# Order of the small TensorE stages, the place of gamma's spread, and tables padded to 128 rows, in a spectral filter

**Trace summary.** One profiled execution on the slowest core, in us unless ns is written; L12 is line 12 of the kernel. 1 busy time (PEld: TensorE's weight loads), 2 busy tenths in 40 slices (PEclk: granted clock), 3 DMA queues, 4 the chain that ended last, 5 costly groups with the idle time before them and its releaser, 6 DMA issues.

```text
span 1866.9 us, 35859 instructions
## 1 busy us (share of the span) xinstructions
PE 1736.8 (93%) x14658; PEld 1201.3 (64%) x14658; DVE 1008.4 (54%) x2204; ACT 597.3 (32%) x1017; POOL 751.4 (40%) x516
## 2 busy tenths in 40 slices
PE   4779999999999999999999999999999999999995
PEld 1356666676666666676666766667666676666664
DVE  0045674456744676446753468445674468644442
ACT  1333333333233322333323333333323332232221
POOL 0003334443444334344344344443444444455555
PEclk8979999999999999999999999999999999999998
DMA  9984888888887888878797888888888676777763
GB/s 363 379 307 160 323 299 319 285 320 283 324 311 281 310 298 314 319 276 316 292 324 267 300 312 327 306 291 306 302 323 314 245 248 231 264 271 271 273 218 120
DMA packets 149400, 540.91 MB, mean 290 GB/s; under 512 B 17382, under 2 KB 17645, under 8 KB 149238
## 3 DMA queue, kind: packets, MB, share of 16 engines
q1 hardware_dynamic: 112374, 404.39, 61.8%
q0 software_dynamic: 36864, 134.23, 18.3%
HBM read 404.34 MB, written 134.22 MB: 288 GB/s over the span
## 4 chain that ended last, share of the span: by engine, by line
PE 80%; DMA 9%; ACT 3%; SPq 3%; DVE 2%; POOL 1%; issue 1%; DVEq 0%; POOLq 0%
PE ps L459 46%; PE ps L488 7%; PE ps L476 7%; PE ps L509 6%; PE ps L419 4%; DMA xn<-in_xn 4%; DMA out<-res 3%; PE ps L558 3%; ACT zs L661 2%; DMA res<-in_xm 1%; PE ps L614 1%; SPq L345 1%; POOL res L397 1%; DVE res L971 1%; PE ps L446 1%
## 5 line engine op out<-in xcount | busy, mean ns | idle before, releaser
L397 POOL TENSOR_TENSOR res<-res,zs 128x1024 f32<-128x1024 f32 x256 | 604.8, 2362 | 1026.6 <-DVE zs L958 1023.8
L459 PE MATMUL ps<-wrt_sb,xc 128*128 128x256 f32 x4096 | 1003.8, 391 | 0.0
L459 PEld LDWEIGHTS ps<-wrt_sb,xc 128*128 128x128 f32 x4096 | 751.4, 192 | 222.4 <-issue 107.5
L958 DVE SCALAR_TENSOR_TENSOR zs<-zs,wt,ps 128x256 f32<-128x256 f32 x1024 | 412.5, 476 | 470.3 <-PE ps L488 470.3
L661 ACT ACTIVATE zs<-ps 128x512 f32<-128x512 f32 x512 | 305.5, 597 | 792.8 <-PE ps L459 792.8
L971 DVE TENSOR_TENSOR res<-res,ps 128x512 f32<-128x512 f32 x512 | 317.3, 681 | 239.5 <-PE ps L509 177.2
L400 POOL DMA_DIRECT2D out<-res x256 | 146.4, 572 | 80.8 <-POOL res L397 65.0
L476 PE MATMUL ps<-zs,kn 128*8 128x256 f32 x2048 | 137.1, 386 | 38.8 <-ACT zs L661 38.4
L509 PEld LDWEIGHTS ps<-comb_sb,turned 32*128 32x128 f32 x4096 | 125.9, 186 | 43.9 <-issue 34.1
L509 PE MATMUL ps<-comb_sb,turned 32*128 32x128 f32 x4096 | 150.2, 283 | 1.8 <-DVE res L971 0.9
L488 PE MATMUL ps<-dsb,expand_sb 8*128 8x256 f32 x2048 | 146.6, 400 | 3.7 <-issue 2.3
(11 more groups left out here) (122 smaller groups left out, 680.7 us busy)
## 6 DMA issues: line engine op xcount, KB each, us to landing
xc<-in_xc SPq DMA_DIRECT2D x256, 512.0 KB, 4.8
res<-in_xm SPq DMA_DIRECT2D x256, 512.0 KB, 4.4
out<-res POOLq DMA_DIRECT2D x256, 512.0 KB, 4.6
xn<-in_xn SPq DMA_DIRECT2D x224, 512.0 KB, 6.6
res<-in_xn SPq DMA_DIRECT2D x32, 512.0 KB, 13.6
comb_sb<-in_comb SPq DMA_DIRECT2D x1, 256.0 KB
wrt_sb<-in_wrt SPq DMA_DIRECT2D x1, 256.0 KB
wrg_sb<-in_wrg SPq DMA_DIRECT2D x1, 256.0 KB
```

What stands on the lines that cost most here:

```text
L397: nc.gpsimd.tensor_tensor(v, v, zs[:, t % ZS, :, :], ALU.add).then_inc(r_add, 1)
L459: last = mm(ps[:, pair, C * i:C * (i + 1)], xc[:, t % XS, h, P * n:P * (n + 1)], wrt_sb[:, h, :], start=(h == 0), stop=(h == CH - 1))
L958: stt(v, v, wt[:, b % 2, n:n + 1], ps[:, 2 + j, C * e:C * (e + 1)], ALU.mult, ALU.add).then_inc(y_set, 1)
```

**Timings so far.**

| | before |
|---|---|
| time, median of 3 | 1869.75 us (1861.37 to 1875.84) |
| the profiled execution: its time, its span | 1868.63 us, 1866.9 us |
| TensorE matmul busy | 1736.8 us (93%) |
| TensorE weight load busy | 1201.3 us (64%) |
| VectorE busy | 1008.4 us (54%) |
| GpSimd busy | 751.4 us (40%) |
| ScalarE busy | 597.3 us (32%) |
| granted TensorE clock, mean | 0.976 of full speed |
| DMA | 540.91 MB, mean 290 GB/s |
| chain that ended last | TensorE 80%, DMA 9%, ScalarE 3%, SyncE's queue 3%, VectorE 2% |

**Computes.**

```python
xf = fftshift(fft2(x, norm='ortho'))                       # x: 8 images, 256 channels, 128 x 128
mag = abs(xf).mean(axis=1)                                 # over channels
center = mag[:, 61:68, 61:68].reshape(8, 49)
params = relu(center @ w1 + b1) @ w2 + b2                  # three numbers for each image
kern = _aniso_kernels(params)                              # a normalised 7 x 7 Gaussian for each image
real_f, imag_f = conv(xf.real, kern), conv(xf.imag, kern)  # same kernel for all channels, zero padding 3
rr, ii = einsum('bchw,oc->bohw', real_f, wr), einsum('bchw,oc->bohw', imag_f, wr)
return ifft2(ifftshift(complex(rr, ii)), norm='ortho').real + x
```

**Change tried.** The slot numbers of the small stages are new, and so are the slots in which the loads of a front group are issued. In TensorE's order gamma's spread moves from behind the third product of a unit to behind the fourth; in VectorE's order `gamma_add` moves behind the third slot of the unit. `fold`, `spread_m`, `ks2` and `kap` have 128 rows, of which the added ones are zero, where they had 39 or 49; the matmuls that read them (`AT_WKN`, `AT_KN`, `AT_INIT`) contract over 128 rows. One more memset clears `kap`.

```diff
--- before.py
+++ after.py
@@ -84,23 +84,27 @@
 ROUNDS = term_rounds()
 
 
-AT_SPEC, AT_FREQ, AT_HID, AT_PAR, AT_EPS, AT_EPST, AT_TAB, AT_WKN, AT_KN, AT_KAP = 0, 1, 8, 12, 16, 18, 23, 25, 26, 30
-AT_BT = {2: 0, 4: 1, 6: 2, 10: 3}
-AT_BM = {3: 0, 5: 1, 7: 2, 11: 3}
-AT_INIT = {37: 0, 41: 1, 43: 2, 47: 3}
-AT_RAW = {14: 0, 19: 1, 27: 2, 33: 3, 39: 4, 45: 5, 52: 6, 58: 7}
-AT_TURN = {15: 0, 20: 1, 28: 2, 34: 3, 40: 4, 46: 5, 53: 6, 59: 7}
-AT_LOAD = {7 * g + 2 * i: (g, i) for g in range(FG) for i in range(4)}
-AT_ROUND = {25 + i // 2: range(i, i + 2) for i in range(0, len(TERMS), 2)}
+
+
+AT_SPEC, AT_FREQ, AT_HID, AT_PAR, AT_EPS, AT_EPST, AT_TAB, AT_WKN, AT_KN, AT_KAP = 3, 4, 12, 16, 19, 20, 28, 32, 33, 36
+AT_BT = {0: 0, 5: 1, 8: 2, 10: 3}
+AT_BM = {1: 0, 6: 1, 9: 2, 11: 3}
+AT_INIT = {42: 0, 45: 1, 46: 2, 48: 3}
+AT_RAW = {15: 0, 23: 1, 27: 2, 35: 3, 43: 4, 47: 5, 55: 6, 59: 7}
+AT_TURN = {18: 0, 24: 1, 30: 2, 37: 3, 44: 4, 50: 5, 56: 6, 60: 7}
+LOAD_SLOTS = [0, 2, 4, 6, 8, 10, 12, 14, 16, 18, 20, 22, 24, 26, 28, 30, 32, 34, 35, 37, 38, 39, 41, 42, 44, 46, 47, 49,
+              50, 52, 53, 54]
+AT_LOAD = {s: divmod(i, 4) for i, s in enumerate(LOAD_SLOTS)}
+AT_ROUND = {30 + i // 2: range(i, i + 2) for i in range(0, len(TERMS), 2)}
 FLAT = [t for now in ROUNDS for t in now]
-AT_PAD = {49: 0, 52: 1, 54: 2, 57: 3}
-AT_GT = {51: 0, 54: 1, 56: 2, 61: 3}
-
-AT_TOTAL, AT_MAG, AT_CENTRE, AT_RAD, AT_HALF, AT_LAM, AT_EXPO, AT_EXP, AT_NORM, AT_CMAP = 3, 5, 6, 15, 16, 18, 19, 21, 22, 24
-
-FIRST_RAW = {5: 0, 8: 1, 11: 2, 13: 3, 15: 4, 17: 5, 19: 6, 22: 7}
-FIRST_TURN = {10: 0, 12: 1, 14: 2, 16: 3, 18: 4, 20: 5, 23: 6, 25: 7}
-FIRST_MIX = {32: 0, 40: 1, 50: 2, 58: 3}
+AT_PAD = {51: 0, 52: 1, 55: 2, 58: 3}
+AT_GT = {52: 0, 54: 1, 57: 2, 61: 3}
+
+AT_TOTAL, AT_MAG, AT_CENTRE, AT_RAD, AT_HALF, AT_LAM, AT_EXPO, AT_EXP, AT_NORM, AT_CMAP = 5, 6, 7, 19, 20, 22, 23, 25, 26, 29
+
+FIRST_RAW = {6: 0, 9: 1, 12: 2, 14: 3, 17: 4, 19: 5, 21: 6, 25: 7}
+FIRST_TURN = {11: 0, 13: 1, 15: 2, 18: 3, 20: 4, 22: 5, 26: 6, 28: 7}
+FIRST_MIX = {34: 0, 40: 1, 51: 2, 58: 3}
 
 
 def a_order():
@@ -179,12 +183,12 @@
         for aa, bb in ((a, b), (KS - 1 - a, KS - 1 - b)) if b != R else ():
             t = np.einsum("rp,sq->pqrs", v[aa], v[bb]).real
             corner[:, i, :] += t.reshape(49, 49)
-    fold = np.zeros((32 + KS, NR, P))
+    fold = np.zeros((P, NR, P))
     for row, s, part, j, p in TERMS:
         fold[32 * part + j + R, row, :] += -s / P * nyq[:, p]
-    spread_m = np.zeros((NR, NR, NR, P))
+    spread_m = np.zeros((P, NR, P))
     for r in range(NR):
-        spread_m[r, :, r, :] = nyq.T
+        spread_m[NR * r:NR * (r + 1), r, :] = nyq.T
     expand = np.zeros((4, 32, P))
     expand[:, :NR, :] = nyq.T
     comb = np.zeros((4, 4, 8, H // CN, CN, 4))
@@ -214,7 +218,7 @@
     return {
         "proj": f32(proj), "waves_m": f32(waves_m), "gather": f32(gather), "freq": f32(freq), "trig": f32(trig),
         "grid": f32(np.stack([xx, yy], 1)), "corner": f32(corner), "ident": f32(np.eye(P)),
-        "fold": f32(fold), "spread_m": f32(spread_m.reshape(NR * NR, NR, P)),
+        "fold": f32(fold), "spread_m": f32(spread_m),
         "expand": f32(expand.reshape(P, P)),
         "comb": f32(comb.reshape(P, H // CN, CN * 4)),
     }
@@ -248,8 +252,8 @@
         grid = sb("grid_sb", [P, 2, 63])
         corner = sb("corner_sb", [49, len(CORNER_PAIRS), 49])
         ident = sb("ident_sb", [P, P])
-        fold = sb("fold_sb", [32 + KS, NR, P])
-        spread_m = sb("spread_m_sb", [NR * NR, NR, P])
+        fold = sb("fold_sb", [P, NR, P])
+        spread_m = sb("spread_m_sb", [P, NR, P])
         expand = sb("expand_sb", [P, P])
         comb = sb("comb_sb", [P, H // CN, CN * 4])
         wrt_sb = sb("wrt_sb", [P, CH, C])
@@ -268,10 +272,10 @@
         hid_rep = sb("hid_rep", [32, P])
         g1, g2, g3, g4 = (sb(f"g{i}", [P, 63]) for i in range(1, 5))
         kern = sb("kern", [P, 63])
-        ks2 = sb("ks2", [32 + KS, P])
+        ks2 = sb("ks2", [P, P])
         cmap = sb("cmap", [49, 49])
         eps_t = sb("eps_t", [49, C])
-        kap = sb("kap", [49, C])
+        kap = sb("kap", [P, C])
 
         ptab = kap[0:KS, :].rearrange("p (t m) -> p t m", t=2)
 
@@ -319,7 +323,7 @@
                   (spread_m, tab["spread_m"]), (expand, tab["expand"]), (comb, tab["comb"]),
                   (wrt_sb, wrt), (wrg_sb, wrg), (w1a_sb, w1a), (w1b_sb, w1b), (b1_sb, b1), (w2_sb, w2), (b2_sb, b2)]
         CONST_READY = 16 * len(consts)
-        MEMSETS = 4
+        MEMSETS = 5
 
         at_a = a_order()
 
@@ -645,11 +649,11 @@
                 slot(p, s + 1)
                 if 2 * u >= EARLY:
                     mix(2 * u + 1, 0)
-                if u >= -GLAG:
-                    gamma_spread(u)
                 slot(p, s + 2)
                 if 2 * u >= EARLY:
                     mix(2 * u + 1, 1)
+                if u >= -GLAG:
+                    gamma_spread(u)
                 slot(p, s + 3)
                 if u >= 0:
                     project(u)
@@ -746,7 +750,7 @@
                          ps[:, A, :].rearrange("p (r n) -> p r n", r=4)).then_inc(a_read, 1)
                 if s == AT_KAP:
                     bank_full("kap", q)
-                    copy(kap[:], ps[0:49, A, 0:C]).then_inc(a_read, 1)
+                    copy(kap[0:49, :], ps[0:49, A, 0:C]).then_inc(a_read, 1)
                 if s in AT_PAD:
                     v = AT_PAD[s]
                     act.wait_ge(gamma_done, q + 1)
@@ -812,6 +816,7 @@
             nc.vector.memset(bmix[:, NR * C:8 * C], 0.0).then_inc(const_set, 1)
             nc.vector.memset(kn8[:], 0.0).then_inc(const_set, 1)
             nc.vector.memset(ks2[:], 0.0).then_inc(const_set, 1)
+            nc.vector.memset(kap[:], 0.0).then_inc(const_set, 1)
             dve.wait_ge(const_in, CONST_READY)
             dve.wait_ge(const_set, MEMSETS)
 
@@ -1004,10 +1009,10 @@
                     weigh(u - 1)
                 slot(p, s)
                 slot(p, s + 1)
+                slot(p, s + 2)
                 if u >= -GLAG:
                     for i in range(4):
                         gamma_add(u, i)
-                slot(p, s + 2)
                 slot(p, s + 3)
             weigh(NB * UNITS - 1)
```

**Estimate beforehand.** The prediction took TensorE, busy 93% of the span with an in-order queue, to bound the kernel. Its sum: 1870 - 48 - 15 - 10 + 15, about 1812 us, range 1775 to 1855 us.

**After the run.** Change in run time: -2.9%.

The changed kernel takes 1814.34 us (median of 4 runs, 1811.5 to 1815.23), against 1870.14 us before (median of 4); the ratio is 0.9706 (95% interval 0.9675 to 0.9737), so 56 us or 2.9% are gone. The profiled execution took 1813.7 us, its span is 1811.9 us, and the mean granted clock fell from 0.976 to 0.969.

A forecast was written before the change was run, and what follows sets the result against it.

The forecast's parts named there:

- the row projection's wait: TensorE's row projection waiting for ScalarE's copy of the last product: should go nearly whole, 38 us plus perhaps 10 us more.
- two other waits: TensorE's tables waiting for VectorE's normalisation, 11.2 us, and front projection waiting for its load, 8.2 us: about 15 us saved.
- changes of the array's division: On TensorE, some 180 changes saved at an estimated 0.1 us each: 15 us at most, 10 counted.
- a VectorE that is late: At rounds of gamma, three units per image, up to 1 us late, the next gamma spread waits: 15 us lost.
- 10 us hidden behind modelled ends: At the row projection's wait: modelled ends hide part of each wait, so perhaps 10 us more than 38 us goes.
- The padded products cost nothing: Matmuls on tables padded to 128 rows: no cost, since padding adds rows of the array, not columns.
- 0.3 us of room: Between gamma's end and the next spread: VectorE's additions take 2.48 us, 2.85 us are available, fitting by some 0.3 us.

**Why the prediction held, and which of its terms did not.**

The forecast was 1812 us (1775 to 1855), as a sum: 48 us for the row projection's wait, 15 us for two other waits, 10 us for changes of the array's division, nothing for the padding, less 15 us for a VectorE that is late. Measured were 1814 us. The main step held, and it carries the outcome. Three of the other terms were off and their errors cancel, so that the sum came out within 2 us is luck.

- **The main cause.** With gamma's spread moved behind the last product and nothing else changed, the kernel took 1822.9 us, 0.976 of before: 45 of the 56 us. Most of that is the wait that the forecast named: the row projection waits for ScalarE's copy of the last product. Idle time ahead of it fell from 38.4 to 2.1 us in the changed kernel, because 1.1 us of gamma's spread now cover that copy. That this idle time was real, and not a way of drawing pipelined work, was shown without moving anything: with only the wait inside the row projection put off by six matmuls the kernel took 1851.6 us (0.9906 of before). The forecast added 10 us hidden behind modelled ends. The trace has 4 us of them: a product ahead of such a wait is drawn with 1.99 us and takes 1.93 from start to start, 68 times. The term was about 40, not 48.

- **The division of the array was priced too low.** A stage whose matmuls use fewer than 128 rows or columns divides TensorE's array in another way than the products do. The forecast took 0.1 us for each of some 180 changes of division, as an estimate without a row, called that 15 us at most (it is 18) and counted 10. The price was right and the count was not, because it has to be made by sides: a product costs 1.73 us from start to start between stages that use the whole array, 1.82 us with one such neighbour and 1.93 us with none. 727 sides of products faced another division before and 449 after, 28 us, of which the padding alone makes 6; in the sum of the trace products lost 24 us, and the front projections, which now stand beside other divided stages, 4.2 us. The Trainium skill, "TensorEngine Tiling (Array Packing)", section "Key Properties", says that a change of the tiling mode, not of the tile alone, drains TensorE. The trace agrees that such a change costs time, 0.1 us a side beside a product; that it is a drain no run here shows.

- **"The padded products cost nothing" was half of the truth.** They do cost nothing, but they also save: with only the tables padded from 39 and 49 to 128 rows the kernel took 1856.0 us, 0.9934 of before, 12 us less. A matmul that contracts over 49 rows costs its neighbour the same 0.1 us as any other division of the array. The corner's spread for two waves took 1.06 us with 49 rows and 0.87 us with 128, and the product ahead of it 1.92 and 1.83 us. Here the forecast's reasoning was wrong: it asked what the added rows cost, not what the short operand was costing.

- **The loss on the other side was priced too low, and a place was missed.** The next row spread waits until VectorE's four additions have emptied gamma's banks. The forecast put the lateness of VectorE at the rounds of gamma, 15 us. It is there, 9.5 us in eight waits of mostly 1.1 us, but the larger part is the corner map, which the forecast did not name: 2.05 + 1.96 us of VectorE's work before, 3.61 + 1.95 us after, and now, with a round of gamma behind it, directly ahead of those additions. In each of seven images TensorE stood for about 2.7 us, 19.3 us in all, and idle time ahead of the row spread rose from 3.7 to 32.5 us. The move alone did not make this stall: with gamma's spread moved and the old slot numbers none of the waits stood behind the corner map, and with the corner map done two slots earlier in the changed kernel the seven stalls of 2.7 us are gone. The forecast had given the additions 0.3 us of room and had not laid VectorE's longest small stage beside it.

- **Behind this stall the clock is low, which the forecast left out on both sides.** Behind 2.7 us of idle time the granted clock was 0.53 for the next 4.4 us, and a product took 3.14 us from start to start instead of 1.73; in all seven images the clock there was 0.50 to 0.61. Before, the wait for kern (VectorE's normalised kernel) often did the same:

```profile
884.06 0.35 PE L588 MATMUL ps<-kern,trig_sb 7*128 7x7 f32 x2 [2.11 <-DVE kern L899]
...
886.48 3.68 PE L459 MATMUL ps<-wrt_sb,xc 128*128 128x256 f32 x8
```

Behind five of its seven waits (1.66 to 2.90 us) the clock of the next 4.4 us was 0.50 to 0.78, behind the other two (1.73 and 1.76 us) it was 1.00. The change removed that one and made another. With the corner map moved two slots ahead the kernel took 1787.8 us, and its span was 30.0 us shorter than the changed kernel's, 17 us of it idle time and 13 us work. The length of a stall does not decide alone, though: with gamma's spread moved and nothing else, a stall of 2.80 us at the row spread was followed by a clock of 1.00.

- **The two other waits.** The one for kern went as forecast, 14.1 to 3.1 us. The front projection's did not: 8.2 us before and 8.4 after, since 5.1 us of it now wait for VectorE to read bank A. The new slot numbers alone on the kernel before did not help (1.0046 of before, interval 1.002 to 1.0071), and front projections wait 23.1 us there for VectorE to read bank A, against nothing before. With the old slot numbers put back into the changed kernel it took 1813.4 us, the same within the intervals. So of the three parts of the change, the move and the padding carry the gain, and the renumbering as it stands is worth nothing by itself or together with them: it saves changes of division and gives the time back in the stall at the corner map. With that stall removed by one slot number it is 26 us ahead of the old numbering.

What stays open: the parts multiply to 0.976 x 0.9934 x 1.0046 = 0.974, the whole is 0.9706, and the intervals of the parts are too wide to say whether they help each other. Why the corner map's multiplication takes 3.61 us in the changed kernel and 2.05 us before was not tested by a run of its own, but the traces point to GpSimd: it takes 1.22 us where no addition of GpSimd runs beside it, 2.05 us where 1.16 us of one overlap it (in all seven images of the kernel before), and 3.61 us where a whole one does, 2.37 us (in all seven of the changed kernel). What decides whether the clock falls behind a stall stays open too.

**What to carry to other kernels.**

Ahead of a stage that waits for the copy of the last result, put an independent stage that is longer than the copy, and then look at once at who has to empty that stage's banks: the room that was in front of the old wait is now behind the moved stage, and every small stage that the emptying engine does ahead of it has to fit in. Count changes of the array's division by sides, and count short contractions as one of them: padding with zero rows up to 128 gained 12 us here for a few lines. Where several causes are worth a few microseconds each, sum the start-to-start intervals of the timeline by neighbour before you guess at them.

**What the runs showed of the hardware that was not expected.**

- Contracting over 128 rows is faster than over 49 where the neighbours use the whole array: 0.87 against 1.06 us for two matmuls (four records), and 12 us over the kernel.
- The same VectorE multiplication (49 x 1029, float32) took 1.22, 2.05 or 3.61 us, with none, 1.16 or 2.37 us of a GpSimd addition beside it.
- Idle time of 2.7 us in a queue that is otherwise full was followed by 4.4 us at a granted clock of 0.50 to 0.61 in seven of seven images. Behind seven waits of 1.1 to 1.6 us at rounds of gamma, one in each image, the clock was 1.00 four times and 0.63 to 0.66 three times, and behind a stall of 2.80 us in the kernel with only gamma's spread moved it was 1.00. Two stretches of the changed kernel behind waits of 1.1 us, then that one:

```profile
708.30:712.70 4.40, 4.40 (x24) 3.44 (x25) 3.89 (x11) 0.00 (x0) 1.46 (x1) 0.63 1.00 370
923.70:928.10 4.40, 4.37 (x31) 3.71 (x32) 3.89 (x11) 0.60 (x1) 1.42 (x1) 1.00 0.95 321
980.90:985.30 4.40, 4.36 (x33) 3.74 (x34) 3.16 (x8) 1.46 (x3) 1.41 (x1) 1.00 0.93 346
```
